# Interaction tower of a recommender on one core: low parts in two operations, zero products at the head, the dense part of three tiles moved into the fifth look-up

## Chip, cores, metric

One Trainium2 chip, one NeuronCore of it. The metric is the device time of one execution in microseconds (us); lower is better.

## What is computed

512 samples, 26 fields. For each sample one row of 128 numbers is taken from each field's table, the dense vector of 128 numbers is put beside them, and the 27 vectors are multiplied with one another. The 351 products of different vectors and the dense vector go through three layers.

```python
e = jnp.stack([tbl_0[ids[:, 0]], ..., tbl_25[ids[:, 25]]], axis=1)
combined = jnp.concatenate([e, r_dense_x[:, None, :]], axis=1)
interact = jnp.einsum('bfd,bgd->bfg', combined, combined)
z = interact[:, _TRIU_I, _TRIU_J]
h = jnp.concatenate([z, r_dense_x], axis=1)
h = jnp.maximum(h @ W_top1 + b_top1, 0.0)
h = jnp.maximum(h @ W_top2 + b_top2, 0.0)
y = h @ W_top3
```

Tables have 1000 to 125000 rows; W_top1 is 479 x 512, W_top2 512 x 256, W_top3 256 x 1; all is fp32.

## The kernel before

The batch is cut into four tiles of 128 samples. The rows come in two ways.

**Look-ups.** Twelve small tables (1000 or 1250 rows) are loaded whole, and TensorE looks rows up by a product with one-hot columns. The twelve fields form six couples `c` = 0 to 5; this text calls them look-up 1 to 6. The table of a field is cut into 8 or 10 rows of 125 or 128 table lines (`CHUNKS`); for each such row `k` VectorE compares the ids, spread over all partitions, with the row's numbers (`make_onehot`, L484). The product runs in a fast fp32 format that drops bits, so the table is split: ScalarE casts it to its `high` part (`make_high`, L565), VectorE subtracts that from the table to get its `low` part (L497), and both are multiplied with the same one-hot (`product`, L315). Look-ups 1 to 3 serve 512 samples, 4 to 6 the 384 of tiles 1 to 3. One-hots lie in a ring of `RING` = 7; for couples 1 to 4 ScalarE makes the last row of each. VectorE's order in a couple is: three one-hots (`AHEAD`), two low parts, the remaining one-hots. TensorE's (`look_up`): the high products of three rows, then high of row k + 3 and low of row k in turn. A couple's sums lie in two PSUM banks, `look_ps` for even `c`, `mlp_ps` for odd `c` (`look_banks`), and ScalarE copies them to `known` (`save_look_up`, L571). The ids of the first two couples are spread over the partitions by a small product (`widen`, L310), those of the others by a DMA.

**Gathers.** The other rows (6 fields of tile 0, 14 fields of each tile) come by 62 indirect DMAs, issued one after another by GpSimd (L282), in groups that TensorE transposes (`turn`, L357, six groups for tile 0, four for each later tile, the last of two fields) and ScalarE places (`save_turn`, L588).

**Tiles.** `gram` (L378) multiplies a sample's 27 vectors with one another, in four parts of 32 samples. The parts of tile 0 stand inside look-up 6, behind rows 1, 3, 5, 7. VectorE transposes and packs the products (`pack`, L505, L521), TensorE transposes the pairs (`turn_pairs`, L386), then come layer 1 (L392, twelve products onto the dense part of L366), layer 2 (L406) and layer 3 (L414). The parts of tile t + 1 are put between the layers of tile t.

The order on each engine is written out by hand, and every dependence is a semaphore. The dense part of layer 1 waits for look-up 6's eviction, since both use `mlp_ps`:

```python
            look_up(5, between)
            pe.wait_ge(look_saved, COUPLES)
            ...
            dense(0, range(N1))
            ...
                    layer2(t, range(3, N1))
                    dense(t + 1, range(N1))
```

h1 is saved in four rows of 128: three by VectorE (`N1_DVE` = 3, L532), one by ScalarE (L624).

## Time and profile before

| | before |
|---|---|
| median of 3 runs (lowest, highest) | 111.73 us (111.4, 112.56) |
| the profiled execution | 111.49 us |
| its span, first to last instruction | 109.7 us |
| TensorE busy | 97.6 us (89%) |
| VectorE, ScalarE, GpSimd busy | 62.6, 54.3, 67.9 us |
| granted TensorE clock, mean | 1.000 |
| look-ups end (last product's eviction starts) | 62.53 us |
| tiles 1, 2: layer 3 of the tile before starts | 76.22, 88.69 us |

Engines: PE is TensorE (PEld its weight loads), DVE VectorE, ACT ScalarE, POOL GpSimd, SP SyncE. Rows of the timeline give start, length in us, engine, line, operation, out<-in, shapes and the number of instructions merged into one row; in brackets the idle time before it and who ended it. An fp32 product appears as two matmul records, and some records can be missing.

### The profile page before, as it was taken

What the parts mean: (1) busy time and instruction counts of PE and PEld (TensorE: products, weight loads), DVE (VectorE), ACT (ScalarE), POOL (GpSimd) and SP (SyncE); (2) the same over time, 40 slices, a digit from 0 to 9 for tenths busy, and PEclk for the clock granted to TensorE, in tenths of its full rate; (3) what the DMA queues carried; (4) which work ended last, traced back from release to release, by engine and by line L of the source; (5) the groups of instructions that cost most, each with busy time, mean ns of one, the idle gap of its engine ahead of it and who ended that gap; (6) DMA issues with size and microseconds to landing.
All of it is one profiled execution on the core that took longest, in us unless ns stands there. A gap on an engine that the chain in (4) does not pass through costs nothing.

```text
span 109.7 us, 3454 instructions
## 1 busy us (share of the span) xinstructions
PE 97.6 (89%) x1526; PEld 82.4 (75%) x1526; DVE 62.6 (57%) x120; ACT 54.3 (50%) x69; POOL 67.9 (62%) x72
## 2 busy tenths in 40 slices
PE   0569999999998997996999789998999989996992
PEld 0226888888887995995888579986889858994970
DVE  2099899899889999999920340302602072306130
ACT  3489006767786395399352199324771162121112
POOL 3788787877777777778677776777767710000000
PEclk9999999999999999999999999999999999999999
DMA  2999998888887895121212211122111210000000
GB/s 43 326 408 389 372 402 273 285 277 241 319 267 259 215 395 191 48 60 39 57 48 61 69 49 51 54 58 66 54 49 54 60 42 0 6 6 6 0 0 1
DMA packets 5321, 15.35 MB, mean 140 GB/s; under 512 B 1749, under 2 KB 1749, under 8 KB 5306
## 3 DMA queue, kind: packets, MB, share of 16 engines
q1 hardware_dynamic: 3170, 10.53, 27.2%
q0 software_dynamic: 1984, 4.07, 12.7%
q10 hardware_dynamic: 152, 0.53, 1.4%
q8 instruction: 12, 0.20, 0.7%
q14 instruction: 3, 0.02, 0.1%
HBM read 15.12 MB, written 0.00 MB: 138 GB/s over the span
## 4 chain that ended last, share of the span: by engine, by line
PE 75%; DVE 13%; ACT 4%; DMA 4%; issue 1%; SPq 0%
PE mlp_ps L315 17%; PE look_ps L315 17%; PE mlp_ps L392 11%; PE gram_ps L378 9%; DVE low L497 8%; PE look_ps L406 8%; PE turn_ps L357 5%; DMA table<-tab_dram 4%; PE mlp_ps L366 4%; DVE onehot L484 3%; ACT high L565 2%; PE look_ps L414 2%; ACT vecs L588 1%; PE gram_ps L386 1%; DVE dots L505 1%
## 5 line engine op out<-in xcount | busy, mean ns | idle before, releaser
L282 POOL DMA_INDIRECT rows<-tbl_dram,ids_rows x62 | 66.9, 1078 | 19.5 <-issue 18.3
L484 DVE TENSOR_SCALAR onehot<-ids_wide,row_ids 128x768 fp32r<-128x768 int32 (+2 forms) x50 | 33.4, 710 | 5.3 <-ACT ids_wide L559 2.5
L315 PE MATMUL look_ps<-onehot,high 128*128 128x512 f32 (+1 forms) x52 | 16.2, 420 | 1.7 <-ACT high L565 0.8
L588 ACT COPY vecs<-turn_ps 128x512 f32<-128x512 f32 (+1 forms) x16 | 9.8, 619 | 14.2 <-PE turn_ps L357 14.2
L505 DVE STREAM_TRANSPOSE dots<-gram_ps 128x864 f32<-128x864 f32 x4 | 4.3, 1083 | 21.4 <-PE gram_ps L378 15.8
L315 PE MATMUL mlp_ps<-onehot,high 128*128 128x384 f32 (+1 forms) x56 | 15.0, 369 | 1.3 <-DVE onehot L484 1.3
L497 DVE TENSOR_TENSOR low<-table,high 128x1024 fp32r<-128x1024 f32 (+1 forms) x12 | 15.7, 1349 | 0.0
L315 PEld LDWEIGHTS look_ps<-onehot,high 128*128 128x128 f32 x52 | 10.3, 210 | 5.0 <-DVE onehot L484 3.1
L315 PE MATMUL mlp_ps<-onehot,low 128*128 128x384 f32 (+1 forms) x56 | 14.0, 353 | 0.0
L315 PE MATMUL look_ps<-onehot,low 128*128 128x512 f32 (+1 forms) x52 | 13.9, 376 | 0.0
L565 ACT CAST high<-table 128x1024 fp32r<-128x1024 f32 (+1 forms) x12 | 13.3, 1155 | 0.9 <-DMA table<-tab_dram 0.9
L378 PEld LDWEIGHTS gram_ps<-vecs 128*27 128x27 f32 x1024 | 10.7, 104 | 3.1 <-issue 1.7
L378 PE MATMUL gram_ps<-vecs 128*27 128x27 f32 x1024 | 12.8, 192 | 0.0
L392 PE MATMUL mlp_ps<-pairs_t,w_sb 128*128 128x128 f32 x96 | 12.5, 282 | 0.2 <-DVE pairs_t L529 0.2
L392 PEld LDWEIGHTS mlp_ps<-pairs_t,w_sb 128*128 128x128 f32 x96 | 11.2, 191 | 0.8 <-DVE pairs_t L529 0.6
L315 PEld LDWEIGHTS mlp_ps<-onehot,high 128*128 128x128 f32 x56 | 9.5, 188 | 2.7 <-DVE onehot L484 2.0
L577 ACT COPY vecs<-known 128x896 f32<-128x896 f32 (+2 forms) x5 | 11.4, 2289 | 0.0
L315 PEld LDWEIGHTS look_ps<-onehot,low 128*128 128x128 f32 x52 | 9.9, 193 | 1.4
L315 PEld LDWEIGHTS mlp_ps<-onehot,low 128*128 128x128 f32 x56 | 10.1, 188 | 0.7
L532 DVE TENSOR_SCALAR h<-mlp_ps,small_sb 128x128 f32<-128x128 f32 x12 | 3.5, 345 | 12.4 <-PE mlp_ps L392 12.4
L406 PE MATMUL look_ps<-h,w_sb 128*128 128x128 f32 x64 | 9.0, 286 | 0.2 <-DVE h L532 0.2
L357 PE MATMUL turn_ps<-ident,rows 128*128 128x128 f32 x56 | 8.4, 275 | 0.0
(40 smaller groups left out, 66.7 us busy)
## 6 DMA issues: line engine op xcount, KB each, us to landing
table<-tab_dram SPq DMA_DIRECT2D x6, 640.0 KB, 6.0
table<-tab_dram SPq DMA_DIRECT2D x5, 512.0 KB, 6.2
ids_wide<-ids_onehot_dram SPq DMA_DIRECT2D x4, 512.0 KB, 5.3
rows<-tbl_dram,ids_rows POOLq DMA_INDIRECT x62, 3.1
w_sb<-w_dram SPq DMA_DIRECT2D x1, 768.0 KB, 8.0
table<-tab_dram ACTq DMA_DIRECT2D x1, 512.0 KB, 5.1
w_sb<-w_dram SPq DMA_DIRECT2D x1, 512.0 KB, 9.1
known<-xt_dram SPq DMA_DIRECT2D x1, 256.0 KB, 8.0
```

Source lines behind the costliest of these rows:

```text
L282: nc.gpsimd.indirect_dma_start(rows[:, place, :], None, tables[field], bass.IndirectOffsetOnAxis(ap=ids_rows[:, at:at + 1], axis=0)).then_ ...
L315: return nc.tensor.matmul(look_banks(c)[:, f, samples(c)], part(2 * c + f)[:, k, :], onehot[:, (CHUNK0[c] + k) % RING, f, samples(c)], sta ...
L357: mm = nc.tensor.transpose(turn_ps[:, (NFIRST + u) % 2, n * P:(n + 1) * P], rows_at(t, i), ident[:])
L378: mm = nc.tensor.matmul(gram_ps[32 * j:32 * j + SLOTS, bq // QB, q * SLOTS:(q + 1) * SLOTS], v, v, start=True, stop=True)
L392: mm = nc.tensor.matmul(mlp_ps[:, n // N1_DVE, h_cols[n % N1_DVE]], w1_sb[:, c, n * P:(n + 1) * P], pairs_t[:, c, :], start=False, stop=(c ...
L406: mm = nc.tensor.matmul(look_ps[:, m, 0:P], w2_sb[:, n, m * P:(m + 1) * P], h1[:, n, :], start=(n == 0), stop=(n == N1 - 1))
L484: nc.vector.tensor_scalar(onehot[:, at % RING, 0:FIELDS_OF[c], samples(c)], wide_of(c), row_ids[:, (CHUNKS[c] - 8) // 2, k:k + 1], None, A ...
L497: nc.vector.tensor_tensor(low_of(i), table_of(i), high_of(i).bitcast(F32), ALU.subtract).then_inc(low_ready, 1)
L505: nc.vector.transpose(dots[:], gram_ps[:, :, 0:QB * SLOTS].rearrange("p h (q g) -> p g h q", g=SLOTS)).then_inc(dots_ready, 1)
L565: copy(high_of(i), table_of(i)).then_inc(high_ready, 1)
L577: return copy(vecs[:, t % 2, :, slots], known[:, slots, bass.ts(t, P)].rearrange("p s b -> p b s"))
L588: copy(vecs[:, t % 2, :, KNOWN + g.start:KNOWN + g.stop], spread(turn_ps[:, (NFIRST + u) % 2, :], len(g))).then_inc(turn_saved, 1)
```

## The change

Five edits, made together:

- Each low part is made by two operations over half of its rows; the count that others wait for rises with the second.
- Products of zeros run on TensorE at the head: two of 256 columns before the first spread of ids, one behind each of the two spreads (`WARM`). Their operand, `pairs_t`, is zeroed by VectorE as its first operation. Their sums go to `turn_ps` and are not used.
- The dense part of layer 1 for tiles 1 to 3 is computed in the fifth look-up, in `look_ps`: two products of 384 columns behind row 2, two behind row 6. ScalarE copies each pair to `dense_sums`, and before each of the later tiles puts 512 sums back into `mlp_ps` (`place_dense`), onto which layer 1 adds. The weights it needs are loaded earlier, between two tables.
- The banks of even and odd look-ups are swapped, so the last look-up no longer lies in `mlp_ps`, and tile 0's dense part stands inside it, behind row 4. h1 is shared two and two between VectorE and ScalarE.
- In the third tile the last turn of tile 3 and all four parts of its products stand behind layer 1, and the last part behind layer 3.

The code that makes ScalarE's one-hot rows is written for any rows, but makes the same ones.

```diff
-N1_DVE = N1 - 1
+N1_DVE = N1 // 2
+
+WARM = [2, 1, 1]
...
         def look_banks(c):
-            return look_ps if c % 2 == 0 else mlp_ps
+            return mlp_ps if c % 2 == 0 else look_ps
...
+                if i == 7:
+                    sp.dma_start(w1_sb[:, PAIR_CHUNKS, :], w1[:, PAIR_CHUNKS * H1:]).then_inc(wx_landed, 16)
             sp.dma_start(small_sb[:], small).then_inc(small_landed, 16)
-            sp.dma_start(w1_sb[:, PAIR_CHUNKS, :], w1[:, PAIR_CHUNKS * H1:]).then_inc(wx_landed, 16)
...
+            def warm(n):
+                for _ in range(n):
+                    nc.tensor.matmul(turn_ps[:, 0, 0:2 * P], pairs_t[:, 0, :],
+                                     pairs_t[:, 1:3, :].rearrange("p c b -> p (c b)"), start=True, stop=True)
...
+            def later_dense(half):
+                if half == 0:
+                    pe.wait_ge(look_saved, COUPLES - 2)
+                    pe.wait_ge(x_landed, 16)
+                    pe.wait_ge(wx_landed, 16)
+                else:
+                    pe.wait_ge(dense_saved, half)
+                for b in range(2):
+                    n = 2 * half + b
+                    mm = nc.tensor.matmul(look_ps[:, b, 0:BATCH - P], w1_sb[:, PAIR_CHUNKS, n * P:(n + 1) * P],
+                                          known[:, DENSE, P:], start=True, stop=True)
+                mm.then_inc(dense_done, 1)
...
+            pe.wait_ge(zeros_ready, 1)
+            warm(WARM[0])
...
             widen(0)
+            warm(WARM[1])
             widen(1)
+            warm(WARM[2])
...
-            look_up(4)
+            look_up(4, {2: [lambda: later_dense(0)], 6: [lambda: later_dense(1)]})
...
+            between[4] = [first_dense]
             look_up(5, between)
-            pe.wait_ge(look_saved, COUPLES)
...
+                elif t + 2 == TILES:
+
+                    layer1(t, sums)
+                    turn(t + 1, 3)
+                    pe.wait_ge(y_saved, t)
+                    gram(t + 1, 0)
+                    layer2(t, range(0, 2))
+                    gram(t + 1, 1)
+                    layer2(t, range(2, N1))
+                    gram(t + 1, 2)
+                    layer3(t)
+                    gram(t + 1, 3)
...
-                    nc.vector.tensor_tensor(low_of(i), table_of(i), high_of(i).bitcast(F32), ALU.subtract
-                                            ).then_inc(low_ready, 1)
+                    half = CHUNKS[c] // 2
+                    for ks in (slice(0, half), slice(half, CHUNKS[c])):
+                        ins = nc.vector.tensor_tensor(low_of(i)[:, ks, :], table_of(i)[:, ks, :],
+                                                      high_of(i)[:, ks, :].bitcast(F32), ALU.subtract)
+                    ins.then_inc(low_ready, 1)
...
+            def place_dense(t):
+
+                act.wait_ge(h1_saved[0], t * N1_DVE)
+                act.wait_ge(h1_saved[1], t * N1_DVE)
+                copy(mlp_ps[:, :, 0:N1_DVE * P].rearrange("p b (n s) -> p b n s", s=P),
+                     dense_sums[:, :, (t - 1) * P:t * P].rearrange("p (b n) s -> p b n s", b=2)).then_inc(dense_placed, 1)
...
             save_look_up(3)
-            make_row(4)
+            make_rows(4)
+            save_later_dense(0)
             make_high(10)
             make_high(11)
+            save_later_dense(1)
             save_turn(0, 2)
```

How the order moves on TensorE, at three places (line numbers are each kernel's own; L315 is L318 in the change, L357 L362, L366 L378, L378 L405, L386 L415, L392 L423, L406 L434, L414 L442).

The end of the fifth look-up and the head of the sixth, before:

```order
L315 MATMUL look_ps<-onehot,high 128x384 x2
L315 MATMUL look_ps<-onehot,low 128x384 x8
L357 MATMUL turn_ps<-ident,rows 128x128 x2
L315 MATMUL mlp_ps<-onehot,high 128x384 x8
L315 MATMUL mlp_ps<-onehot,low 128x384 x2
L357 MATMUL turn_ps<-ident,rows 128x128 x4
```

The same place in the change; L393 is the dense part of tiles 1 to 3:

```order
L318 MATMUL mlp_ps<-onehot,high 128x384 x2
L318 MATMUL mlp_ps<-onehot,low 128x384 x2
L393 MATMUL look_ps<-known,w_sb 128x384 x2
L318 MATMUL mlp_ps<-onehot,low 128x384 x6
L362 MATMUL turn_ps<-ident,rows 128x128 x2
L318 MATMUL look_ps<-onehot,high 128x384 x8
L318 MATMUL look_ps<-onehot,low 128x384 x2
L362 MATMUL turn_ps<-ident,rows 128x128 x4
```

The second pair of dense products stands before the last three rows' low products (the first pair stands four rows earlier), and the sums of the two look-ups have changed banks.

The end of the sixth look-up and the first tile, before:

```order
L378 MATMUL gram_ps<-vecs 27x27 x32
L315 MATMUL mlp_ps<-onehot,low 128x384 x4
L366 MATMUL mlp_ps<-known,w_sb 128x128 x4
L357 MATMUL turn_ps<-ident,rows 128x128 x6
L386 MATMUL gram_ps<-ident,pairs 128x128 x2
L386 MATMUL look_ps<-ident,pairs 128x128
L392 MATMUL mlp_ps<-pairs_t,w_sb 128x128 x6
L378 MATMUL gram_ps<-vecs 27x27 x32
```

The same place in the change:

```order
L405 MATMUL gram_ps<-vecs 27x27 x32
L318 MATMUL look_ps<-onehot,low 128x384 x4
L362 MATMUL turn_ps<-ident,rows 128x128 x6
L415 MATMUL gram_ps<-ident,pairs 128x128 x2
L415 MATMUL look_ps<-ident,pairs 128x128
L423 MATMUL mlp_ps<-pairs_t,w_sb 128x128 x6
L405 MATMUL gram_ps<-vecs 27x27 x32
```

The four dense products are gone from here; they stand eight products of the look-up earlier.

The third tile, from its layer 3 of the tile before to its own last product group, before:

```order
L414 MATMUL look_ps<-h,small_sb 1x128 x2
L357 MATMUL turn_ps<-ident,rows 128x128 x6
L386 MATMUL gram_ps<-ident,pairs 128x128 x2
L386 MATMUL look_ps<-ident,pairs 128x128
L392 MATMUL mlp_ps<-pairs_t,w_sb 128x128 x6
L378 MATMUL gram_ps<-vecs 27x27 x32
L392 MATMUL mlp_ps<-pairs_t,w_sb 128x128 x6
L378 MATMUL gram_ps<-vecs 27x27 x32
L406 MATMUL look_ps<-h,w_sb 128x128 x6
L378 MATMUL gram_ps<-vecs 27x27 x32
L406 MATMUL look_ps<-h,w_sb 128x128 x2
L366 MATMUL mlp_ps<-known,w_sb 128x128 x4
```

In the change, from the turns on:

```order
L362 MATMUL turn_ps<-ident,rows 128x128 x4
L415 MATMUL gram_ps<-ident,pairs 128x128 x2
L415 MATMUL look_ps<-ident,pairs 128x128
L423 MATMUL mlp_ps<-pairs_t,w_sb 128x128 x12
L362 MATMUL turn_ps<-ident,rows 128x128 x2
L405 MATMUL gram_ps<-vecs 27x27 x32
L434 MATMUL look_ps<-h,w_sb 128x128 x4
L405 MATMUL gram_ps<-vecs 27x27 x32
L434 MATMUL look_ps<-h,w_sb 128x128 x4
L405 MATMUL gram_ps<-vecs 27x27 x32
L442 MATMUL look_ps<-h,small_sb 1x128 x2
L405 MATMUL gram_ps<-vecs 27x27 x32
```

Two of the six turns (the last group of rows) move behind layer 1, no part of tile 3's products stands inside layer 1, and layer 3 stands before the last part instead of behind it.

## Rows read from the trace of the kernel before

**Rows 1.** The page: shares of the chain that ended last, by engine.

```profile
PE 75%; DVE 13%; ACT 4%; DMA 4%; issue 1%; SPq 0%
```

**Rows 2.** The chain in order of time: start us, us, what.

```profile
31.42 2.80 DVE low L497 x2
...
73.89 0.89 PE mlp_ps L366 x8
```

**Rows 3.** TensorE's timeline at the head, and a window's busy times with its clock.

```profile
2.90 1.19 PE L310 MATMUL gram_ps<-ids_flat,pick 4*128 4x512 f32 x2 [2.90 <-DVE ids_flat L539]
...
8.07 1.22 PE L315 MATMUL look_ps<-onehot,high 128*128 128x512 f32 x2
...
8.07 1.65 PE L315 MATMUL look_ps<-onehot,high 128*128 128x512 f32 x3
...
12.12 0.63 PE L315 MATMUL look_ps<-onehot,high 128*128 128x512 f32 x2
12.59 0.62 PE L315 MATMUL look_ps<-onehot,low 128*128 128x512 f32 x2
...
11.00:12.00 1.00, 1.00 (x4) 0.81 (x3) 1.00 (x2) 0.00 (x0) 0.73 (x1) 1.00 1.06 395
```

**Rows 4.** TensorE's timeline: the fourth row of look-ups 5 and 6.

```profile
43.31 0.61 PE L315 MATMUL look_ps<-onehot,high 128*128 128x384 f32 x2 [0.81 <-DVE onehot L484]
...
51.79 0.62 PE L315 MATMUL mlp_ps<-onehot,high 128*128 128x384 f32 x2 [1.04 <-DVE onehot L484]
```

**Rows 5.** TensorE's timeline behind look-up 6.

```profile
63.38 1.16 PE L366 MATMUL mlp_ps<-known,w_sb 128*128 128x128 f32 x8 [0.89 <-ACT known L571]
64.38 0.82 PE L357 MATMUL turn_ps<-ident,rows 128*128 128x128 f32 x6
```

**Rows 6.** VectorE's timeline: low parts of look-ups 1 and 5.

```profile
7.25 2.34 DVE L497 TENSOR_TENSOR low<-table,high 128x1024 fp32r<-128x1024 f32 x2
9.51 3.57 DVE L484 TENSOR_SCALAR onehot<-ids_wide,row_ids 128x1024 fp32r<-128x1024 f32 x5
...
39.84 2.89 DVE L497 TENSOR_TENSOR low<-table,high 128x1280 fp32r<-128x1280 f32 x2
```

**Rows 7.** Groups by line and shape: busy us, mean ns, idle before.

```profile
L497 DVE TENSOR_TENSOR low<-table,high 128x1280 fp32r<-128x1280 f32 x6 | 8.7, 1484 | 0.0
...
L497 DVE TENSOR_TENSOR low<-table,high 128x1024 fp32r<-128x1024 f32 x6 | 7.0, 1214 | 0.0
```

**Rows 8.** TensorE's timeline: turns of two tiles, and the end.

```profile
76.79 0.88 PE L357 MATMUL turn_ps<-ident,rows 128*128 128x128 f32 x6
...
89.26 0.96 PE L357 MATMUL turn_ps<-ident,rows 128*128 128x128 f32 x6
...
99.53 0.60 PE L414 MATMUL look_ps<-h,small_sb 128*1 128x128 f32 x4
101.04 0.56 PE L386 MATMUL gram_ps<-ident,pairs 128*128 128x128 f32 x2 [0.92 <-DVE pairs L521]
...
104.89 2.05 PE L406 MATMUL look_ps<-h,w_sb 128*128 128x128 f32 x16 [0.22 <-DVE h L532]
```

**Rows 9.** GpSimd's timeline, two gathers; and the landing of all 62.

```profile
40.36 1.78 POOL L282 DMA_INDIRECT rows<-tbl_dram,ids_rows  x1 [0.30 <-issue]
...
87.29 0.94 POOL L282 DMA_INDIRECT rows<-tbl_dram,ids_rows  x1 [0.30 <-issue]
...
DMA to landing us min/median/max: 2.4/3.1/6.8
```

**Rows 10.** ScalarE's timeline behind look-up 6 and in the tiles.

```profile
62.53 0.80 ACT L571 COPY known<-mlp_ps 128x768 f32<-128x768 f32 x1 [4.23 <-PE mlp_ps L315]
...
65.07 1.01 ACT L588 COPY vecs<-turn_ps 128x512 f32<-128x512 f32 x2 [0.17 <-PE turn_ps L357]
...
87.73 0.67 ACT L588 COPY vecs<-turn_ps 128x512 f32<-128x512 f32 x1 [2.20 <-PE turn_ps L357]
...
90.64 0.45 ACT L588 COPY vecs<-turn_ps 128x256 f32<-128x256 f32 x1
```

More of the change, by code:

```diff
@@ L101, in by_act, with rows_made @@
 def by_act(c, k):
-    return c in ACT_COUPLES and k == CHUNKS[c] - 1
-def dve_rows(c, k):
-    return sum(not by_act(a, b) for a in range(c + 1) for b in range(CHUNKS[a] if a < c else k + 1))
-def act_rows(c):
-    return sum(a <= c for a in ACT_COUPLES)
+    return k in ACT_ROWS.get(c, [])
+def rows_made(c, k, act):
+    return sum(by_act(a, b) == act for a in range(c + 1) for b in range(CHUNKS[a] if a < c else k + 1))
 def row_place(t, i):
@@ L170, in build @@
         blank = sem("blank")
+        zeros_ready = sem("zeros_ready")
+        dense_done = sem("dense_done")
+        dense_saved = sem("dense_saved")
+        dense_placed = sem("dense_placed")
         consts_ready = sem("consts_ready")
@@ L327, in look_up @@
                     pe.wait_ge(look_saved, c - 1)
+                if c == COUPLES - 1:
+                    pe.wait_ge(dense_saved, 2)
                 for k in range(AHEAD):
@@ L362, in rows_at, with first_dense @@
                 return rows[:, row_place(t, i), :]
-            def dense(t, ns):
-                for n in ns:
+            def warm(n):
+                for _ in range(n):
+                    nc.tensor.matmul(turn_ps[:, 0, 0:2 * P], pairs_t[:, 0, :],
+                                     pairs_t[:, 1:3, :].rearrange("p c b -> p (c b)"), start=True, stop=True)
+            def first_dense():
+                pe.wait_ge(look_saved, COUPLES - 1)
+                for n in range(N1):
                     nc.tensor.matmul(mlp_ps[:, n // N1_DVE, h_cols[n % N1_DVE]], w1_sb[:, PAIR_CHUNKS, n * P:(n + 1) * P],
-                                     known[:, DENSE, bass.ts(t, P)], start=(n % N1_DVE == 0), stop=False,
+                                     known[:, DENSE, 0:P], start=(n % N1_DVE == 0), stop=False,
                                      skip_group_check=True)
+            def later_dense(half):
[10 more added lines that the diff above has]
+                mm.then_inc(dense_done, 1)
             def gram(t, part):
@@ L384, in turn_pairs @@
                 for c in range(PAIR_CHUNKS):
+                    if t == 0 and c == 2:
+                        pe.wait_ge(look_saved, COUPLES)
                     pe.wait_ge(pairs_packed, t * PAIR_CHUNKS + (c + 1))
@@ L388, in layer1 @@
             def layer1(t, sums):
+                if t > 0:
+                    pe.wait_ge(dense_placed, t)
                 for c, n in sums:
@@ L394, in layer1 @@
                                           skip_group_check=True)
-                    if c == PAIR_CHUNKS - 1 and n >= N1_DVE - 1:
+                    if c == PAIR_CHUNKS - 1 and n % N1_DVE == N1_DVE - 1:
                         mm.then_inc(h1_done, 1)
@@ L442, in _ @@
             pe.wait_ge(small_landed, 16)
-            dense(0, range(N1))
             sums = [(c, n) for c in range(PAIR_CHUNKS) for n in range(N1)]
@@ L446, in _ @@
                 last = t == TILES - 1
-                if t > 0:
+                if t > 0 and not last:
                     layer3(t - 1)
@@ L465, in _ @@
                         pe.wait_ge(y_saved, t)
-                    layer2(t, range(0, 3))
-                    if t + 2 < TILES:
-                        turn(t + 2, 0)
+                    layer2(t, range(0, 2))
+                    turn(t + 2, 0)
                     gram(t + 1, 2)
-                    layer2(t, range(3, N1))
-                    dense(t + 1, range(N1))
-                    if t + 2 < TILES:
-                        turn(t + 2, 1)
+                    layer2(t, range(2, N1))
+                    turn(t + 2, 1)
                     gram(t + 1, 3)
@@ L538, in _ @@
             dve.wait_ge(ids_in_landed, 16)
-            copy(ids_flat[:], ids_in[:]).then_inc(flat_ready, 1)
+            copy(ids_flat[:], ids_in).then_inc(flat_ready, 1)
             dve.wait_ge(consts_ready, 3)
@@ L623, in save_h1, with save_later_dense @@
                 act.wait_ge(h1_done, t * 2 + 2)
-                nc.scalar.activation(h1[:, N1_DVE, :], mlp_ps[:, 1, h_cols[0]], ACT.Relu,
-                                     bias=b1_sb[:, N1_DVE:N1]).then_inc(h1_saved[1], 1)
+                for n in range(N1_DVE, N1):
+                    nc.scalar.activation(h1[:, n, :], mlp_ps[:, 1, h_cols[n % N1_DVE]], ACT.Relu,
+                                         bias=b1_sb[:, n:n + 1]).then_inc(h1_saved[1], 1)
+            def save_later_dense(half):
+                act.wait_ge(dense_done, half + 1)
+                copy(dense_sums[:, 2 * half:2 * half + 2, :], look_ps[:, :, 0:BATCH - P]).then_inc(dense_saved, 1)
+            def place_dense(t):
[3 more added lines that the diff above has]
+                     dense_sums[:, :, (t - 1) * P:t * P].rearrange("p (b n) s -> p b n s", b=2)).then_inc(dense_placed, 1)
             save_wide(0)
@@ L680, in _ @@
                 save_h1(t)
+                if t < TILES - 1:
+                    place_dense(t + 1)
                 if t + 2 < TILES:
```

66 lines of the change are left out of this document (35 added, 31 removed).

## Prediction

> **What bounds the kernel now.** The profiled execution took 111.49 us, 0.24 below the median of the three runs (111.73); 109.7 us of it are the span, 1.8 lie around it. I sum in the span and add the 1.8 at the end. 1% of the median is 1.1 us, about what a measurement of this kernel can tell from no change.
>
> I read the page first: TensorE holds 75% of the chain of waits, VectorE 13% [rows 1]. Then the chain in order of time, to see where it leaves TensorE: in look-ups 4 to 6 through VectorE's low parts, behind look-up 6 through an eviction by ScalarE, and from then on it is nearly all TensorE's [rows 2, 5]. So I go through four stretches, each with its own limit.
>
> Head: the recorded granted clock is 1.00, yet in look-up 1 a third product adds 1.65 - 1.22 = 0.43 us to two, which is 512 columns at 1.2 GHz; from 12.12 on two products take 0.47, so 0.235 each, near 512 columns at 2.4 GHz [rows 3]. Before the rise TensorE had worked without a gap from 8.07 on; before that it had little more than the two spreads, of some 1.2 us each.
>
> Look-ups 4 to 6: TensorE waits for a one-hot 0.81 us in look-up 5 and 1.04 in look-up 6, each time for the fourth row, which VectorE makes behind two low parts [rows 4]. Behind look-up 6: 0.89 us for the eviction, then the dense products [rows 5]. Tiles: TensorE without gaps, until 0.92 us before the last transposes and 0.22 before the last layer 2 [rows 8].
>
> A second limit runs beside this. The 62 gathers are issued one behind the other; the last starts at 87.29, and the fastest of all landed 2.4 us after its issue [rows 9], so the last rows are there at 89.7 or later. TensorE takes them in the group at 89.26, which lasts 0.96 where the same group of the tile before took 0.88 [rows 8]. A faster front alone would therefore end in a wait there.
>
> **The change part by part.** *Zero products.* Two of 256 columns in four passes take 4 x 256 / 1.2 GHz = 0.85 us each, from some 1.3 us (an estimate: VectorE writes 384 columns first, at 1.07 ns each) to 3.0, where the first spread starts at 2.90 now [rows 3]: 0.1 to 0.3 us late, and VectorE's first one-hots with it. In exchange TensorE has no gap longer than half a microsecond from 1.3 to 7. I take it that it reaches 2.4 GHz before look-up 1. What that is worth is set by VectorE: its fourth one-hot ends at 9.51 + 3.57 / 5 = 10.2 [rows 6]; shifted by 0.15 and by two more low operations it ends at 10.5. From there four products at 0.235 bring the fifth row's first product to 11.5, where it starts at 12.12 now [rows 3]: **-0.6**. Ends: 0 (the rise comes no sooner) and -0.8.
>
> *Low parts in two.* Two low operations of 1280 elements take 2.89 us together, one alone 1.484, so they follow at 1.405; of 1024 they follow at 2.34 - 1.21 = 1.13 [rows 6, 7]. The difference is 1.07 ns an element, and 1.405 - 1280 x 0.00107 leaves 0.03 of fixed time between starts; the durations alone leave 0.13. I take 0.07 an extra operation, nearer to the spacing, for it is the spacing that the next operation feels. All twelve cost 0.8, but only four stand where TensorE waits (look-ups 4 and 5): **+0.3**, ends 0 and +0.5.
>
> The Trainium skill (VectorE: DVE Perf Modes, section on the TRN2 errata) speaks against this edit: operations that read SBUF pay a fixed latency each, and many small ones pay it every time; its form for two fp32 tensors is (N + 151) / 0.96 GHz. By that an extra operation would be 0.16 us and the time 0.35 us longer than forecast, as an estimate; the durations here agree with the form (1.484 against 1.49), the spacing does not.
>
> *Dense parts of tiles 1 to 3 in look-up 5.* Eight records of 128 columns take 0.89 us [rows 2], so one product is 0.22, and one of 384 columns 0.65 to 0.67: four are 2.6 us more before look-up 6. There the wait of 1.04 disappears, because TensorE comes later than VectorE; VectorE gains no lead beyond that, since its ring holds seven rows. **+1.55**; ends +0.5 (all but the rest hidden under a VectorE that stays the limit) and +2.6. The two evictions on ScalarE (0.8 each, by the look-up's own copy) stand before and behind the casts for look-up 6; the low part that needs the first cast starts later too, so no wait follows.
>
> *Banks swapped, tile 0's dense part inside look-up 6.* It removes the wait of 0.89 and the 1.0 us of products behind it, up to 64.38 [rows 5], and puts 0.9 into look-up 6: **-1.0**. What is late next: the transposes of the pairs come earlier than VectorE has packed them, **+0.15** (ends 0 and 0.4); and the first product group of tile 1 needs ScalarE's copy, placement and two evictions, which end at 66.1 now, 3.6 us behind the last look-up product [rows 10]. TensorE has only six transposes, three more and six products of layer 1 to do until then, 0.65 + 0.6 + 1.65 = 2.9: **+0.65**, ends 0.3 and 0.9.
>
> *Tiles.* Three times 0.89 of dense products go [rows 2]: **-2.7**. In their place ScalarE puts back 512 sums (0.67 us, as an eviction of that size) and does a second row of h1 (about the 0.36 of VectorE's); it waits 2.20 us there [rows 10], so this is covered. Without the cover it would cost 1.0 a tile.
>
> *Third tile.* With the last turn behind layer 1, the first product group of tile 3 waits for its eviction, 0.45 us [rows 10] behind a transpose of 0.27, less what it would have taken anyway: +0.6. Layer 3, which now runs inside the wait for packing (at 99.53), stands ahead of the last product group: +0.6 [rows 8]. Layer 1 uncut saves two changes of kind, -0.2 (an estimate), and the rows are no longer waited for, -0.1: **+0.9**, ends +0.2 and +1.3.
>
> *h1 in two halves.* VectorE starts its rows one product (0.22) earlier, which is the gap before the last layer 2 [rows 8]: **-0.2**, ends 0 and -0.4.
>
> Sum: -0.6 + 0.3 + 1.55 - 1.0 + 0.15 + 0.65 - 2.7 + 0.9 - 0.2 = -0.95. Span 108.7, time **110.5 us**. The front's gain survives because the last turn moves to about 92, behind the 89.7 of the last rows.
>
> **The rivals.**
> - The clock rises no sooner. For it: the gaps that remain at 4.8 and behind 6.9. Against: now the rise follows the first long stretch without a gap. Then -0.6 turns to about +0.2 for the later spread: 111.3.
> - VectorE remains the limit through look-up 6, so that the dense products are nearly free (+0.5 in place of 1.55): 109.4. For it: TensorE waits there longest. Against: the ring of seven couples both.
> - ScalarE becomes the limit behind look-up 6: its copies and placement, with the two dense evictions and casts ahead of them, come 0.8 later than I sum: 111.3. For it: its queue is in order. Against: it waits 4.23 us before that copy [rows 10].
> - Slower: the gathers. One that starts while a low part runs lasts until 0.8 us behind that operation's end (the one at 40.36 takes 1.78 us, an undisturbed one 0.94, and the low part ran to 41.3 [rows 6, 9]). If a gather now meets two operations' ends in place of one, a third of the two dozen that start between 20 and 50 us (VectorE is in low parts for 2.9 of some 8.5 us there) grow by a half's 0.75, 6 us in all, and the last rows land at 95.7. Tile 3's first product group, due near 93.2, then starts at 96.7, behind transpose and eviction: 3.5 later, 114.0. It decides from the point at which the last rows land behind 92. Against: shorter operations should free a waiting gather sooner.
>
> On that last: the Trainium skill (SBUF — State Buffer, section on who interferes with whom) infers that an operation on two SBUF tensors does not hold up the writing of descriptors. By it this rival falls, and the time stays 110.5; the row of 1.78 us beside a low part does not agree.
>
> **How the numbers follow.** The forecast 0.47, its own range 109.6 to 111.3; the clock 0.16; nearly free dense products 0.19; ScalarE 0.10; gathers 0.08. Faster by over 1% means below 110.6: a little over half of the forecast (0.27), the free products (0.19), a rest of 0.01: 0.47. Slower by over 1% (above 112.85): the gathers, 0.08. Within 1%: 0.45. The ends of the unknown costs added as independent give about 1.3 us to each side; the range 109.2 to 111.9 leaves out the gathers and the far ends.
>
> **What would show it.** Right: products of look-up 1 spaced 0.23 from the start, the fifth row's first near 11.5; no wait at look-up 6's fourth row; 0.5 to 0.7 us idle before tile 1's first product group; tile rounds 0.9 shorter; the last gather starting no later than now; 1.5 us idle before the last transposes. Wrong: spacing of 0.43 until 11 or later, low halves spaced more than 0.8 us apart, or a turn in the third tile that waits for rows.

## Result and profile after

The changed kernel takes 112.55 us (median of 14 executions, 111.82 to 114.94), the kernel before beside it 111.41 (14 executions): a ratio of 1.0103, 95% interval 1.0064 to 1.0141. It was forecast at 110.5 within 109.2 to 111.9; it is 1% slower. This ratio, like those below, is of mean times, without executions more than 1.5% above the fastest of their kernel; medians are of all executions.

The 14 executions fall into two groups. Eight have a mean granted clock of 1.00 and take 111.82 to 112.59 us (112.12 in the middle); six have 0.985 and take 113.33 to 114.94. The profile below is of one of the six (114.48 us, span 112.7); what it shows up to 102 us lies ahead of the fall of the clock.

TensorE's timeline at the head, after (start us, length, engine, line, operation, out<-in, shapes, count, idle before and what ended it); L371 are the zero products:

```profile
1.32 2.08 PE L371 MATMUL turn_ps<-pairs_t 128*128 128x256 f32 x4 [1.32 <-DVE pairs_t L577]
3.33 1.21 PE L313 MATMUL gram_ps<-ids_flat,pick 4*128 4x512 f32 x2
4.47 1.22 PE L371 MATMUL turn_ps<-pairs_t 128*128 128x256 f32 x2
...
7.45 3.17 PE L318 MATMUL mlp_ps<-onehot,high 128*128 128x512 f32 x6
10.90 1.16 PE L318 MATMUL mlp_ps<-onehot,high 128*128 128x512 f32 x2 [0.28 <-DVE onehot L523]
11.90 0.62 PE L318 MATMUL mlp_ps<-onehot,low 128*128 128x512 f32 x2
12.35 0.62 PE L318 MATMUL mlp_ps<-onehot,high 128*128 128x512 f32 x2
...
17.72 2.22 PE L318 MATMUL look_ps<-onehot,high 128*128 128x512 f32 x8
```

This answers to [rows 3]. TensorE is busy from 1.32 almost without a gap, yet the two products from 10.90 on need 1.00 us to the next row, and only from 11.90 on do two take 0.45, the pace of 2.4 GHz; before, that began at 12.12. The fifth row's first product, forecast near 11.5, starts at 12.35, before at 12.12. The first spread starts at 3.33 instead of 2.90. VectorE shows the consequence, and the two halves of the low parts, against [rows 6]:

```profile
5.70 2.08 DVE L523 TENSOR_SCALAR onehot<-ids_wide,row_ids 128x1024 fp32r<-128x1024 f32 x3 [2.93 <-ACT ids_wide L602]
7.70 2.49 DVE L538 TENSOR_TENSOR low<-table,high 128x512 fp32r<-128x512 f32 x4
10.10 5.04 DVE L523 TENSOR_SCALAR onehot<-ids_wide,row_ids 128x1024 fp32r<-128x1024 f32 x7
```

The fourth one-hot starts at 10.10, 0.59 behind the 9.51 of before. TensorE in look-ups 5 and 6 and behind them, against [rows 4, 5]:

```profile
43.93 0.62 PE L318 MATMUL mlp_ps<-onehot,high 128*128 128x384 f32 x2 [0.95 <-DVE onehot L523]
...
46.14 1.45 PE L393 MATMUL look_ps<-known,w_sb 128*128 128x384 f32 x4
...
52.68 1.80 PE L318 MATMUL look_ps<-onehot,high 128*128 128x384 f32 x8
...
65.67 0.82 PE L362 MATMUL turn_ps<-ident,rows 128*128 128x128 f32 x6
66.76 0.56 PE L415 MATMUL gram_ps<-ident,pairs 128*128 128x128 f32 x2 [0.27 <-DVE pairs L563]
...
67.57 1.57 PE L423 MATMUL mlp_ps<-pairs_t,w_sb 128*128 128x128 f32 x12
69.29 0.73 PE L405 MATMUL gram_ps<-vecs 128*27 128x27 f32 x64
```

The wait of 1.04 in look-up 6 and that of 0.89 behind it are gone, as forecast. The turns behind look-up 6 start at 65.67, before at 64.38. What follows them, up to tile 1's first product group (69.29 above), stood before at:

```profile
65.69 1.60 PE L392 MATMUL mlp_ps<-pairs_t,w_sb 128*128 128x128 f32 x12 [0.17 <-DVE pairs_t L529]
67.22 0.97 PE L378 MATMUL gram_ps<-vecs 128*27 128x27 f32 x64
```

TensorE in the tiles and at the end, against [rows 8]:

```profile
77.39 0.64 PE L442 MATMUL look_ps<-h,small_sb 128*1 128x128 f32 x4
77.96 0.87 PE L362 MATMUL turn_ps<-ident,rows 128*128 128x128 f32 x6
79.24 0.49 PE L415 MATMUL gram_ps<-ident,pairs 128*128 128x128 f32 x2 [0.40 <-DVE pairs L563]
...
89.61 0.64 PE L442 MATMUL look_ps<-h,small_sb 128*1 128x128 f32 x4 [0.34 <-ACT h L636]
...
94.35 0.38 PE L362 MATMUL turn_ps<-ident,rows 128*128 128x128 f32 x2
95.37 0.73 PE L405 MATMUL gram_ps<-vecs 128*27 128x27 f32 x64 [0.65 <-ACT vecs L631]
...
102.51 0.56 PE L415 MATMUL gram_ps<-ident,pairs 128*128 128x128 f32 x2 [1.45 <-DVE pairs L563]
103.09 0.33 PE L415 MATMUL look_ps<-ident,pairs 128*128 128x128 f32 x1
103.41 4.54 PE L423 MATMUL mlp_ps<-pairs_t,w_sb 128*128 128x128 f32 x24
```

The last transposes wait 1.45 us instead of 0.92, and the 24 products of the last layer 1 take 4.54 where they took 2.88 in the kernel before:

```profile
101.79 2.88 PE L392 MATMUL mlp_ps<-pairs_t,w_sb 128*128 128x128 f32 x24
```

Windows of the changed kernel show the clock there (length, busy time and instructions, granted clock, DMA share, GB/s):

```profile
101.00:102.50 1.50, 0.06 (x6) 1.00 0.04 11
103.00:104.00 1.00, 0.98 (x7) 1.00 0.00 0
104.00:107.00 3.00, 3.00 (x16) 0.50 0.02 5
108.00:110.00 2.00, 1.97 (x16) 1.00 0.00 0
```

From 104 to 107 us, behind 1.5 us with almost no work and another 1.5 with work, the granted clock is 0.50, that is 1.2 GHz in place of 2.4.

### The profile page after: what moved, and what is told of

The parts are those of the page before. It is cut to its first block, busy times and chain, and to the rows that moved or that the text cites. A ratio compares the mean times of both kernels' runs of the same rounds, so it can differ in the third digit from the quotient of the medians.

```text
span 112.7 us, 3467 instructions
## 1 busy us (share of the span) xinstructions
PE 103.6 (92%) x1518; PEld 85.2 (76%) x1518; DVE 62.4 (55%) x129; ACT 58.3 (52%) x78; POOL 66.3 (59%) x72
## 4 chain that ended last, share of the span: by engine, by line
PE 76%; DVE 15%; ACT 4%; issue 3%; DVEq 0%
PE look_ps L318 18%; PE mlp_ps L318 16%; PE gram_ps L405 11%; PE mlp_ps L423 11%; PE look_ps L434 7%; DVE low L538 7%; DVE onehot L523 5%; PE turn_ps L362 4%; PE look_ps L393 2%; DVE dots L547 2%; ACT vecs L631 2%; PE turn_ps L371 2%; PE look_ps L442 1%; PE gram_ps L415 1%; PE gram_ps L313 1%
## 5 line engine op out<-in xcount | busy, mean ns | idle before, releaser
L285 POOL DMA_INDIRECT rows<-tbl_dram,ids_rows x62 | 65.2, 1052 | 19.5 <-issue 18.6
L318 PE MATMUL mlp_ps<-onehot,high 128*128 128x512 f32 (+1 forms) x52 | 16.6, 427 | 1.2 <-DVE onehot L523 1.2
L538 DVE TENSOR_TENSOR low<-table,high 128x512 fp32r<-128x512 f32 (+1 forms) x24 | 16.6, 754 | 0.0
L318 PE MATMUL look_ps<-onehot,high 128*128 128x384 f32 (+1 forms) x56 | 15.1, 373 | 0.4 <-DVE onehot L523 0.4
L405 PEld LDWEIGHTS gram_ps<-vecs 128*27 128x27 f32 x1024 | 11.2, 104 | 4.7 <-issue 3.3
L405 PE MATMUL gram_ps<-vecs 128*27 128x27 f32 x1024 | 13.5, 192 | 1.3 <-ACT vecs L631 0.6
L318 PE MATMUL mlp_ps<-onehot,low 128*128 128x512 f32 (+1 forms) x52 | 14.0, 375 | 0.0
L318 PE MATMUL look_ps<-onehot,low 128*128 128x384 f32 (+1 forms) x56 | 14.0, 353 | 0.0
L423 PE MATMUL mlp_ps<-pairs_t,w_sb 128*128 128x128 f32 x96 | 13.8, 304 | 0.0
L318 PEld LDWEIGHTS mlp_ps<-onehot,high 128*128 128x128 f32 x52 | 10.2, 209 | 4.3 <-DVE onehot L523 2.3
L423 PEld LDWEIGHTS mlp_ps<-pairs_t,w_sb 128*128 128x128 f32 x96 | 12.8, 215 | 0.5 <-issue 0.2
L620 ACT COPY vecs<-known 128x896 f32<-128x896 f32 (+2 forms) x5 | 11.5, 2292 | 0.0
L318 PEld LDWEIGHTS mlp_ps<-onehot,low 128*128 128x128 f32 x52 | 9.8, 191 | 1.6
L318 PEld LDWEIGHTS look_ps<-onehot,high 128*128 128x128 f32 x56 | 9.4, 188 | 1.9 <-DVE onehot L523 1.2
L318 PEld LDWEIGHTS look_ps<-onehot,low 128*128 128x128 f32 x56 | 10.1, 188 | 0.7
L574 DVE TENSOR_SCALAR h<-mlp_ps,small_sb 128x128 f32<-128x128 f32 x8 | 2.4, 347 | 12.1 <-PE mlp_ps L423 12.1
L434 PE MATMUL look_ps<-h,w_sb 128*128 128x128 f32 x64 | 9.0, 286 | 0.0
L362 PE MATMUL turn_ps<-ident,rows 128*128 128x128 f32 x56 | 8.5, 274 | 0.0
```

The costliest lines, as they stand in the source:

```text
L285: nc.gpsimd.indirect_dma_start(rows[:, place, :], None, tables[field], bass.IndirectOffsetOnAxis(ap=ids_rows[:, at:at + 1], axis=0)).then_ ...
L318: return nc.tensor.matmul(look_banks(c)[:, f, samples(c)], part(2 * c + f)[:, k, :], onehot[:, (CHUNK0[c] + k) % RING, f, samples(c)], sta ...
L362: mm = nc.tensor.transpose(turn_ps[:, (NFIRST + u) % 2, n * P:(n + 1) * P], rows_at(t, i), ident[:])
L405: mm = nc.tensor.matmul(gram_ps[32 * j:32 * j + SLOTS, bq // QB, q * SLOTS:(q + 1) * SLOTS], v, v, start=True, stop=True)
L423: mm = nc.tensor.matmul(mlp_ps[:, n // N1_DVE, h_cols[n % N1_DVE]], w1_sb[:, c, n * P:(n + 1) * P], pairs_t[:, c, :], start=False, stop=(c ...
L434: mm = nc.tensor.matmul(look_ps[:, m, 0:P], w2_sb[:, n, m * P:(m + 1) * P], h1[:, n, :], start=(n == 0), stop=(n == N1 - 1))
```

## Experiments

Where a run is set against before, it is the kernel before on the same chip, run in turn with it. Two runs set against each other may be of different chips; their ratios to before are then the safer measure.

**Third tile in its former order.** The branch for the third tile is taken out; the last turn, the groups and layer 3 stand where they did.

```diff
-                elif t + 2 == TILES:
-                    layer1(t, sums)
-                    turn(t + 1, 3)
...
```

> The changed kernel with the third tile in its former order (last turn in front, parts of tile 3's products inside layer 1, layer 3 inside the last wait for packing). Theory A (the new order costs 0.9 us, and the 1.45 us in which TensorE then waits for the packing of the last pairs is what lets its clock fall): the wait before the last transposes of pairs is 0.9 us or less, no execution has a clock under 0.99, and the time is 111.0 to 111.4. Theory B (the fall of the clock at the end has nothing to do with this wait): about 4 in 10 executions still have 0.985, and the others take 111.2. Theory C (the rows of the last group are late, so that the old place of the turn costs a wait): TensorE waits over 0.5 us at that turn and nothing is gained.

110.97 us (12 executions), 0.9951 of before (0.9924 to 0.9978), every clock 1.00. Theory A in the main: the rest of the change is a gain, the third tile alone turns it over. But the wait at the end is 1.06 us (1.45 in the changed kernel), where at most 0.9 was expected. At the turn TensorE does not wait:

```profile
89.72 0.87 PE L362 MATMUL turn_ps<-ident,rows 128*128 128x128 f32 x6
...
100.59 0.57 PE L415 MATMUL gram_ps<-ident,pairs 128*128 128x128 f32 x2 [1.06 <-DVE pairs L553]
```

**The two parts of the third tile, one at a time.** In the changed kernel layer 3 goes behind the last group again:

```diff
                     gram(t + 1, 2)
-                    layer3(t)
                     gram(t + 1, 3)
+                    layer3(t)
```

> The changed kernel with layer 3 of the third tile behind the last product group again; its last turn and the four groups stay behind layer 1. Theory A (the wait of 1.45 us before the last transposes lets the clock fall, and its length comes from layer 3 having left it): the wait shrinks to 0.9 to 1.1, no execution has a clock under 0.99, and the time falls by the 0.4 to 0.5 us by which layer 3 is hidden again, to 111.6 to 111.8. Theory B (the fall belongs to something else in the new order, the 0.65 us idle before the first group of tile 3 for one): about 4 in 10 executions still have 0.985.

And in the kernel with the former third tile layer 3 alone is put ahead of the last group:

```diff
+                    if t + 2 == TILES:
+                        layer3(t)
                     gram(t + 1, 3)
```

> The changed kernel with the third tile in its former order (110.97 us, 12 executions, none under a clock of 1.00), but layer 3 of that tile ahead of the last product group. Theory A: the wait grows from 1.06 to 1.45, 3 to 5 in 10 executions have 0.985 and take 1.5 us more, and the others take 111.4 to 111.6. Theory B: no execution has a clock under 0.99, and the time is 111.4 to 111.6 in all.

The first: nine executions at 0.999 or 1.00 with 111.41 to 112.50 us (middle 111.80; before 111.84), three at 0.985 with 113.94 to 114.15. The second: eight at 1.00 with 111.27 to 112.61 (middle 112.07), four at 0.985 with 112.97 to 113.15. The waits are as expected, two rows of the first kernel, then one of the second:

```profile
94.89 0.73 PE L405 MATMUL gram_ps<-vecs 128*27 128x27 f32 x64 [0.65 <-ACT vecs L631]
...
101.17 0.57 PE L415 MATMUL gram_ps<-ident,pairs 128*128 128x128 f32 x2 [1.07 <-DVE pairs L563]
```

```profile
101.67 0.56 PE L415 MATMUL gram_ps<-ident,pairs 128*128 128x128 f32 x2 [1.45 <-DVE pairs L555]
```

Against before, the former third tile stands at -0.67, layer 3 ahead at +0.23, the late turn at -0.04, both (the changed kernel at a clock of 1.00, 112.12 in the middle) at +0.71; each is the middle of the executions at a clock of 0.999 or 1.00, 8 to 12 of them, against the median of before beside it. So layer 3 costs 0.75 to 0.9 and the late turn 0.5 to 0.6. The clock falls with either part alone: the long wait is not needed for it. So in the first run theory A has the wait and the time right, but not the clock. In the second it has the wait and the share of falls right, but not the times: the others take 112.07 in the middle, not 111.4 to 111.6, and a fall adds 1.0 us, not 1.5.

**Filling the wait.** Two unused products ahead of the last transposes.

```diff
+                if last:
+                    warm(2)
                 turn_pairs(t)
```

> The changed kernel with two more products of 256 columns, whose sums are not used, on TensorE in the wait for the packing of the last pairs (1.45 us without them). Theory A (this wait is what lets the clock fall): no execution has a clock under 0.99, the last layer 1 takes 2.8 to 3.1 us in all of them, and the time is 111.8 to 112.5 as in the undisturbed executions of the changed kernel. Theory B (the fall has another cause): about 4 in 10 executions still have 0.985 and take 113.3 or more.

112.77 us, one of 11 executions at 0.985 (115.16); another took 114.01 at 1.00. Neither theory is met. One fall in 11 is fewer than 6 in 14, but with so few executions this can be chance, and the filling was not whole: TensorE stood 0.86 us inside it, with no releaser shown.

```profile
100.05 0.92 PE L371 MATMUL turn_ps<-pairs_t 128*128 128x256 f32 x3
101.83 0.48 PE L371 MATMUL turn_ps<-pairs_t 128*128 128x256 f32 x1 [0.86 <-issue]
```

**Zero products.** Out of the changed kernel, out of the one with the former third tile, and, with its operand and `warm` as in the change, alone in the kernel before:

```diff
-WARM = [2, 1, 1]
+WARM = [0, 0, 0]
```

> The changed kernel without its zero products. Of the changed kernel, 8 of 14 executions had a mean clock of 1.00 and took 111.8 to 112.6 us (112.1 in the middle); 6 had 0.985 and took 113.3 to 114.9. Theory A (the zero products do not bring the rise of the clock forward; they only put the first spread 0.43 us later, 3.33 instead of 2.90): products of look-up 1 still follow at 0.43 until about 11.7 us and at 0.23 behind it; look-up 2 begins at 17.4 to 17.6 us instead of 17.72, and the undisturbed executions take 111.7 to 112.0. Theory B (they do bring it forward, and the profiled execution was an exception): the rise comes later than 11.7, look-up 2 begins at 18 or later, and the undisturbed executions take 112.5 or more.

> The changed kernel with the third tile in its former order (110.97 us, 12 executions from 110.84 to 111.72, half of them within 0.06 of the lowest), without its zero products. Theory A (the zero products only put the first spread later): 110.6 to 110.9. Theory B (they make the early rise of the clock likelier: without them look-up 2 begins at 17.5 to 18 in most executions, with them at 17.3 in half): the lowest stays near 110.9, the median comes to 111.4 to 111.7, and the executions spread over 1 us, as those of the kernel before do.

> The kernel before with the zero products at the head and nothing else. Prediction as made: 0.6 us less. Theory A (in every execution the first spread is 0.43 us late, in most the clock rises earlier): the lowest 0.2 to 0.3 above the lowest of before (110.9), the median 0.3 to 0.4 under its median (111.7). Theory B (no effect on the rise): 0.2 to 0.4 more in the lowest and in the median.

The first: 113.18 us in 6 executions, two at 0.985, the four others 111.96 to 113.45; look-up 2 began at 17.92, products stood at 0.43 until 12.79. The second: 111.35 (110.50 to 112.08) against 110.97 (110.84 to 111.72) with them: the lowest is 0.34 lower without, the median 0.38 higher. The third: 111.86 against 111.76, ratio 1.0011 (0.9982 to 1.0040), the lowest 0.4 higher.

One execution of each kernel was profiled. The fast pace sets in at 11.24 to 11.28 us in six of the 11 kernels with two products ahead of the first spread and as late as 12.98 in the others, at 11.41 in the one with a single product there, and between 11.51 and 12.79 in the four without any. So the products seem to bring the rise forward in some executions, but never ahead of look-up 1, and the later first spread costs 0.3 to 0.4, by the lowest times of both pairs; alone in the kernel before no gain is left. The first run comes nearest to its theory B. In the second and third no theory is met in its numbers: the median of the second is only just short of theory B's, its lowest time is lower than that theory had it; the median of the third, 0.3 to 0.4 lower by theory A and 0.2 to 0.4 higher by theory B, is 0.1 higher. That the products help the median of the faster kernel is likely, and not certain with these intervals (0.9951 of before with them, 0.9978 without, 0.9948 to 1.0008).

**Low parts in one operation.** In the changed kernel, and in the one with the former third tile; and the reverse, the split alone in the kernel before:

```diff
-                    for ks in (slice(0, half), slice(half, CHUNKS[c])):
+                    for ks in (slice(0, CHUNKS[c]),):
```

> The changed kernel with each low part in one operation again. Theory A (the split costs 0.07 us a piece where TensorE waits for VectorE, 0.3 us in all): look-up 5 ends 0.3 us earlier than in the changed kernel (52.5) and the undisturbed executions take 111.7 to 111.9. Theory B (it costs more, 0.16 us a piece): 0.6 us earlier, 111.5. Either way the last gather starts 1 to 3 us later than the 85.7 of the changed kernel, since a gather that starts in a low part waits for its end, and this costs nothing.

> The changed kernel with the third tile in its former order and each low part in one operation. Theory A (the split costs 0.43 us between look-up 2 and the first products of tile 0, by the two profiles so far): 110.5 us median, and look-up 6's first product group 37.9 behind the start of look-up 2 in place of 38.3. Theory B (what VectorE gains is given back, since the gathers land later): 110.9 to 111.1, with a wait over 0.3 us at the last turns.

> The kernel before with the low parts in two operations and nothing else. Prediction as made: 0.07 us for each extra operation where TensorE waits, 0.3 us more, and no effect of the gathers. Theory A (the front loses 0.4, the gathers end 2 us sooner, but TensorE comes to the last turn no earlier than before, so nothing is won): 112.0 to 112.2, last gather at 85 to 86. Theory B (it slows the gathers): last gather at 89 or later, 113 or more.

In the changed kernel nothing is won: the four executions at 1.00 take 112.01 to 112.86, where the theories had at most 111.9. With the former third tile one operation is probably slower, 111.44 against 110.97, though the intervals against before overlap (0.9946 to 0.9999, and 0.9924 to 0.9978). From look-up 2 to tile 0's first product group it saves 0.44 us (37.84 against 38.28), but the last gather starts at 88.16 instead of 85.24, and TensorE waits at the last turn for its rows, as theory B had it (in the profiled execution, the longest of the 12):

```profile
91.69 0.41 PE L362 MATMUL turn_ps<-ident,rows 128*128 128x128 f32 x2 [0.65 <-DMA rows<-tbl_dram,ids_rows]
```

Alone in the kernel before, the split gives 0.9999 (0.9966 to 1.0032), with the last gather at 84.33 instead of 87.29. Four of its 12 executions, of 112.86 to 113.00 us at a clock of 1.00, are not in this ratio; the median of all is 111.99, 0.23 above before. So the gathers come sooner and nothing is won by it there, much as theory A said.

**Dense part back in the tiles** (with the former third tile): 

```diff
-            look_up(4, {2: [lambda: later_dense(0)], 6: [lambda: later_dense(1)]})
+            look_up(4)
...
-                    place_dense(t + 1)
...
                     layer2(t, range(2, N1))
+                    dense(t + 1)
```

> The changed kernel with the third tile in its former order, and the dense part of tiles 1 to 3 in the tiles again, as before (no such products in look-up 5, no sums put back). Prediction as made: they cost 1.55 in look-up 5 and give 2.7 in the tiles, so without the move 112.1. Theory A (the cost is 1.7, and only tiles 2 and 3 give 0.9 each, while in tile 1 TensorE then waits for the packing of the pairs and gives 0.3): 111.3. Theory B (with the dense products gone, packing bounds every tile, so the move gains nothing): 110.9.

112.39 us (12 executions) against 110.97; against before +0.67 and -0.67: the move is worth 1.3 to 1.4, a little over the 1.15 summed, and the 112.1 of the prediction as made is nearer than either theory. Its profile has the wait back (1.17 at look-up 6's fourth row).

**The second turn into the time of packing** (tiles 1 and 2). All three have the former third tile: one with one low operation, one with two, and one with two and one zero product less at the head (`WARM = [1, 1, 1]`). ScalarE places that turn behind h2, in an order changed to match:

```diff
                     layer2(t, range(2, N1))
-                    turn(t + 2, 1)
                     gram(t + 1, 3)
...
                 if not last:
+                    if t > 0:
+                        turn(t + 1, 1)
                     turn(t + 1, 2)
```

> As the kernel with the former third tile and each low part in one operation, with the second turn of the next tile but one (four transposes, 0.53 us, in tiles 1 and 2) taken from ahead of the last product group to the place between layer 3 and the other turns, that is into the time in which VectorE packs the pairs; ScalarE saves h2 ahead of that turn. Theory A (packing, 1.75 us behind the last product group, is what the tiles wait for, and what is put into that time costs nothing): 0.7 to 1.0 us less than that kernel, 109.6 to 109.9. Theory B (ScalarE's saves of three turns in a row bound the stretch instead): no gain, with a wait over 0.3 us at a turn or at the first product group of the next tile.

> The former third tile and the second turn moved into the time of packing, as in the run with that move, but with each low part in two operations as in the changed kernel. There, with one operation, the last gather started at 87.7 and TensorE waited 1.26 us for its rows. Theory A (the two operations let the gathers through sooner, and that wait is what the move still lacked): the last gather starts at 85 to 86, TensorE waits under 0.3 us for rows, and the time is 109.5 to 110.0. Theory B (the split does nothing for the gathers, the earlier start in other profiles was chance): the wait stays over 0.8 us and the time is 111 or more.

> As the run above, with one zero product ahead of the first spread in place of two (WARM 1, 1, 1), so that the spread starts at 2.9 and not at 3.3. Theory A (the second one only delays VectorE's first one-hots; the rise of the clock comes as early without it): 0.3 to 0.4 us less than the run above, in the lowest and in the median. Theory B (every gap makes the late rise likelier): the lowest is 0.3 lower, the median the same or higher.

With one operation 111.20 (9 executions, two at 0.985); with two 110.80, 0.9901 of before (0.9870 to 0.9931); with WARM = [1, 1, 1] 110.21, **0.9842 (0.9805 to 0.9880)**, 6 executions: a version that beats both kernels. The times of the first two are 0.8 us or more above what their theories A had (109.6 to 109.9, and 109.5 to 110.0). The pair shows what the split buys. One operation, then two:

```profile
87.92 1.09 PE L362 MATMUL turn_ps<-ident,rows 128*128 128x128 f32 x8
90.27 0.41 PE L362 MATMUL turn_ps<-ident,rows 128*128 128x128 f32 x2 [1.26 <-DMA rows<-tbl_dram,ids_rows]
```

```profile
88.15 1.09 PE L362 MATMUL turn_ps<-ident,rows 128*128 128x128 f32 x8
89.55 0.44 PE L362 MATMUL turn_ps<-ident,rows 128*128 128x128 f32 x2 [0.31 <-ACT vecs L621]
```

The last gather starts at 87.68 in the one and 85.24 in the other, and the wait for rows is gone; the 0.31 left is for ScalarE's eviction. In time the two are not far apart (0.994 of before, 0.991 to 0.997, against 0.9901).

## Why the prediction was wrong

By its own terms; the sum was -0.95, the medians say +1.1. Of these 2.1 us, 0.4 are the fall of the clock, which stood in no term (112.55 against 112.12 in the middle of the executions at 1.00), 0.8 the zero products (+0.2 by look-up 2 instead of -0.6), 0.5 the third tile (1.4 instead of 0.9), 0.1 the low parts. The rest is within what these medians can tell.

- **Zero products, -0.6: failed.** The step was "I take it that it reaches 2.4 GHz before look-up 1". It did not, in any profile, though TensorE then worked from 1.3 us on. Look-up 2 starts 0.21 later, as the first rival had it; alone the edit is worth 0 (1.0011). The term was also more than VectorE would have allowed: its fourth one-hot was to end at 10.5, but the spread came 0.43 later, not 0.15, and the products wait for that one-hot until 10.90. In the six profiles with the earliest fast pace the fifth row's first product starts at 11.92 to 11.97, 0.15 to 0.2 sooner than before and not 0.6.
- **Low parts, +0.3: size right, a gain left out.** 0.44 by the profiles, within the ends. The text put gathers held up by low parts into a rival, and only as its counter-argument that shorter operations might free them; no term of the sum has it. They do, and the last starts 3 us sooner in the kernel before (84.33 against 87.29). By the prediction's own second limit this had a price wherever the last rows and TensorE met at the last turn: with one operation the waits are 0.65 and 1.26 us. The changed kernel can't collect it, because its last turn stands behind layer 1, where with one operation too no wait for rows follows: two of the five edits answer the same limit.
- **Dense parts, +1.55 and -2.7: net right** (1.3 to 1.4 for 1.15). In the profiles with the former third tile, with the move and without it, it costs 1.40 from look-up 2 to tile 0's first product group (38.28 against 36.88) and gives back 2.45 from there to the last but one layer 3. But against before the tiles are not "0.9 shorter" each. With the former third tile the stretch from layer 3 of tile 1 to the last transposes of pairs is 0.91 shorter (11.44 against 12.35), that from layer 3 of tile 0 to layer 3 of tile 1 only 0.26 (12.21 against 12.47). There the last product group takes longer and VectorE starts to pack later behind its start, 1.34 us in the changed kernel (first pair of rows) and 0.79 before (second pair):

```profile
76.33 0.96 PE L405 MATMUL gram_ps<-vecs 128*27 128x27 f32 x64
77.67 1.08 DVE L547 STREAM_TRANSPOSE dots<-gram_ps 128x864 f32<-128x864 f32 x1 [5.92 <-PE gram_ps L405]
```

```profile
75.15 0.74 PE L378 MATMUL gram_ps<-vecs 128*27 128x27 f32 x64
75.94 1.08 DVE L505 STREAM_TRANSPOSE dots<-gram_ps 128x864 f32<-128x864 f32 x1 [5.54 <-issue]
```

TensorE then waits 0.40 for the pairs: packing was next, with almost nothing to spare. The moved products are not the cause, since the profile with the dense part back in the tiles has the same (1.31, and a wait of 0.27). What holds that group up no row names, and which edit brings it no run shows; it is in ten of the 13 profiles of changed kernels, and in none of the three with the order of before.

- **Banks, -1.0, with +0.15 and +0.65: the sum right, its two waits by luck.** From the turns behind look-up 6 to tile 1's first group it is 3.62 where it was 2.84 (64.38 to 67.22), 0.78 for 0.80. But up to layer 1, where the wait for the pairs lies, it is 0.59 more (1.90 against 1.31) for the 0.15 summed, and from there to the group 0.19 more (1.72 against 1.53) for the 0.65. The wait of 0.5 to 0.7 for ScalarE's eviction, named as a sign, is not there (0.45 in two other profiles); the pairs came late instead.
- **h1 in halves, -0.2: right.** The gap ahead of the last layer 2 [rows 8] is gone; from the last layer 1 to layer 2 it is 2.91 where it was 3.10 (101.79 to 104.89), here in the changed kernel with layer 3 behind:

```profile
101.95 2.92 PE L423 MATMUL mlp_ps<-pairs_t,w_sb 128*128 128x128 f32 x24
104.86 2.05 PE L434 MATMUL look_ps<-h,w_sb 128*128 128x128 f32 x16
```

- **Third tile, +0.9: too small.** 1.4 by the runs at a clock of 1.00, of which layer 3 is 0.75 to 0.9 (0.6 was summed) and the late turn 0.5 to 0.6; its gain, not waiting for rows, was nothing once the last gather started at 85.70. Without this edit the change is a gain (-0.67), with it a loss.
- **Not in the sum: the fall of the clock.** The wait before the last transposes was forecast at 1.5 us and came at 1.45, but the prediction asked of TensorE's clock only at the head. None of 104 executions of the kernel before, run beside the experiments, had a mean clock under 0.999, nor had any of 64 of six kernels with the former third tile, whose last wait is 1.06 to 1.07. Of the changed kernel and its two variants with the same third tile (no zero products, one low operation) 10 of 26 had. In the one profile that caught a fall the last layer 1 takes 4.54 us, in the others some 2.9; by the times, in the six kernels with two falls or more, a fall adds 1.0 to 2.3 us. Falls came with 1.45 us of idle time of TensorE at once, with 1.07 and 0.65 some six microseconds earlier, or with 1.07 and a wait of 1.26 ten earlier; but none of 12 executions fell with 1.06 and 0.65 ten earlier. What decides it stays open, and so does why it comes in only some executions of one kernel.

Beside the sizes there was an error of kind: the sum costed a wait by its length. Rivals: the clock's came true in its mechanism. The slower one (gathers later) went the other way. Nearly free dense products are out, since the wait at look-up 6's fourth row is gone, and ScalarE cost at most 0.45 behind look-up 6. The sign came from a place no rival named.

## What to carry over

A wait that is lengthened in order to shorten another must be judged by what TensorE's clock does behind it too, over many executions: here a median hid two groups some 1.4 us apart. When several edits aim at one limit (here the last rows), test each without the others, since one can make the next a pure cost. Before work is taken away from an engine that bounds a stretch, look for the chain that ends next to it (here packing), and move into its shadow what has slack: the second turn in the time of packing gave 0.2 to 0.3 us by the medians, less than the intervals tell apart, where the third tile's reordering took 1.4.

## What the runs showed of the hardware

- The fast pace of products at the head (512 columns in 0.23 us, not 0.43) set in between 11.2 and 13.0 us in all 16 profiles, whether TensorE had been busy since 1.3 us or from 7 on. The recorded granted clock is 1.00 at the head in the profiles with and without zero products, while the fall at the end is recorded as 0.50. The two read differently in the same column.
- Gathers on GpSimd took less time beside VectorE operations of half the length, 1045 ns in the mean instead of 1091. The page's groups for two kernels that differ in this alone (one operation, then two; busy time, mean ns):

```profile
L285 POOL DMA_INDIRECT rows<-tbl_dram,ids_rows x62 | 67.7, 1091 | 19.6 <-issue 18.6
```

```profile
L285 POOL DMA_INDIRECT rows<-tbl_dram,ids_rows x62 | 64.8, 1045 | 19.6 <-issue 18.6
```

- VectorE's four halves of a look-up's low parts, and their mean duration, in the changed kernel (timeline, then groups):

```profile
40.31 3.03 DVE L538 TENSOR_TENSOR low<-table,high 128x640 fp32r<-128x640 f32 x4
```

```profile
L538 DVE TENSOR_TENSOR low<-table,high 128x640 fp32r<-128x640 f32 x12 | 9.1, 819 | 0.0
```

They follow at (3.03 - 0.82) / 3 = 0.737 us, two of them 0.07 more than the 1.405 of one. By the durations (two of 0.819 against one of 1.484) an extra operation would cost 0.15: on VectorE the spacing was the right price.
